# Row sums of multi-hot indices: half of them on TensorE in four column groups

**Trace summary.** The page is one execution under the profiler, slowest core; times in us unless marked ns, Lnnn a source line. Parts: engine busy times, 40 slices in busy tenths (PEclk is TensorE's granted clock), DMA queues, the critical chain, the costliest instruction groups (busy, mean ns, idle before and its releaser), DMA issues.

```text
span 138.3 us, 2181 instructions
## 1 busy us (share of the span) xinstructions
PE 104.5 (76%) x912; PEld 59.0 (43%) x912; DVE 110.5 (80%) x71; ACT 87.9 (64%) x92; POOL 5.0 (4%) x13
## 2 busy tenths in 40 slices
PE   0099999999949659569587595995995959799640
PEld 0056575666424324224234243652642434656330
DVE  0307399999987979879779788799999999989872
ACT  3365373775955957858659568586595699977000
POOL 8600000000000000000000000000000000000000
PEclk9999655899999999999999999999999999959995
DMA  4999999999999999999999999999999999994002
GB/s 128 412 429 427 427 431 427 427 432 432 426 432 432 432 432 437 437 415 437 432 432 424 427 421 418 427 427 427 421 432 427 415 421 412 414 399 174 0 0 76
DMA packets 4937, 52.80 MB, mean 382 GB/s; under 512 B 560, under 2 KB 1200, under 8 KB 1984
## 3 DMA queue, kind: packets, MB, share of 16 engines
q1 hardware_dynamic: 4784, 52.53, 90.3%
q10 hardware_dynamic: 144, 0.13, 0.3%
HBM read 52.01 MB, written 0.66 MB: 381 GB/s over the span
## 4 chain that ended last, share of the span: by engine, by line
DVE 47%; DMA 42%; PE 4%; issue 2%; SPq 1%; ACT 1%; DVEq 1%; ACTq 0%
DMA ring<-x_piece 42%; DVE running_movie L284 15%; DVE running_person L284 13%; DVE running_late L284 9%; DVE inverse L261 4%; PE emb_ps_person L306 3%; DVE running_company L284 2%; DVE divisor L260 1%; DVE is_zero L259 1%; PE movie_sum_ps L318 1%; ACT floats L241 1%; DVEq L283 1%; SPq L196 1%; PE emb_ps_movie L306 0%; DVE result_person L266 0%
## 5 line engine op out<-in xcount | busy, mean ns | idle before, releaser
L241 ACT CAST floats<-ring 128x1024 f32<-128x1024 int32 (+1 forms) x84 | 80.8, 1032 | 33.8 <-DMA ring<-x_piece 32.0
L284 DVE TENSOR_TENSOR running_person<-running_person,ring 128x2048 f32<-128x2048 f32 x23 | 52.7, 2292 | 10.2 <-DMA ring<-x_piece 8.9
L306 PE MATMUL emb_ps_person<-floats,ring 128*64 128x256 f32 x368 | 45.1, 396 | 12.9 <-ACT floats L241 12.9
L306 PEld LDWEIGHTS emb_ps_person<-floats,ring 128*64 128x64 f32 x368 | 23.9, 140 | 34.3 <-ACT floats L241 24.9
L306 PE MATMUL emb_ps_movie<-floats,ring 128*64 128x256 f32 x232 | 29.6, 405 | 5.0 <-ACT floats L241 4.9
L306 PEld LDWEIGHTS emb_ps_movie<-floats,ring 128*64 128x64 f32 x232 | 15.7, 143 | 17.7 <-ACT floats L241 11.4
L284 DVE TENSOR_TENSOR running_movie<-running_movie,ring 128x2048 f32<-128x2048 f32 x9 | 20.6, 2292 | 1.0
L284 DVE TENSOR_TENSOR running_late<-running_late,ring 128x1024 f32<-128x1024 f32 (+1 forms) x12 | 13.6, 1137 | 1.6
L284 DVE TENSOR_TENSOR running_company<-running_company,ring 128x2048 f32<-128x2048 f32 x4 | 9.2, 2293 | 1.8 <-DMA ring<-x_piece 1.6
L306 PE MATMUL emb_ps_person<-floats,head 128*64 128x256 f32 x20 | 4.8, 645 | 7.0 <-ACT floats L241 7.0
L306 PE MATMUL emb_ps_company<-floats,ring 128*64 128x256 f32 x64 | 8.0, 389 | 1.6 <-ACT floats L241 1.6
(11 more groups left out here) (62 smaller groups left out, 42.2 us busy)
## 6 DMA issues: line engine op xcount, KB each, us to landing
ring<-x_piece SPq DMA_DIRECT2D x18, 2304.0 KB, 22.3
head<-x_piece SPq DMA_DIRECT2D x2, 1152.0 KB, 6.8
ring<-x_piece SPq DMA_DIRECT2D x2, 1152.0 KB, 19.0
ring<-x_piece SPq DMA_DIRECT2D x1, 1728.0 KB, 18.4
ring<-x_piece SPq DMA_DIRECT2D x3, 576.0 KB, 15.3
mixed<-x_mixed SPq DMA_DIRECT2D x1, 640.0 KB, 6.4
ring<-x_piece SPq DMA_DIRECT2D x2, 288.0 KB, 15.7
out<-result_category SPq DMA_DIRECT2D x1, 128.0 KB, 14.5
```

Source lines behind the costliest of these rows:

```text
L241: nc.scalar.copy(unit_floats(u)[:, 0:n * BATCH], indices(i, c, n)).then_inc(converted, 1)
L284: nc.vector.tensor_tensor(total, total, indices(i, c, n), ALU.add).then_inc(summed, 1)
L306: last = nc.tensor.matmul(ps[h * FACTORS:(h + 1) * FACTORS, :], w, idx[:, h * HALF:(h + 1) * HALF], start=start, stop=stop)
```

**Timings so far.**

| what | value |
|---|---|
| time, median of 3 runs | 141.06 us (140.67 to 141.15) |
| the profiled execution | 140.06 us, span 138.3 us |
| PE / PEld busy | 104.5 us (76%) / 59.0 us (43%) |
| DVE busy | 110.5 us (80%) |
| ACT busy | 87.9 us (64%) |
| HBM read | 52.01 MB, 381 GB/s over the span |
| chain that ended last | DVE 47%, DMA 42%, PE 4% |

**Computes.**

```python
decades = _norm_rows(d @ W_dec, jnp.sum(d, axis=1))      # 12 indices
movies = m @ W_mov                                       # 7500
decades = _norm_rows(decades, jnp.sum(m, axis=1))
categories = _norm_rows(c @ W_cat, jnp.sum(c, axis=1))   # 32
persons = _norm_rows(p @ W_per, jnp.sum(p, axis=1))      # 12500
companies = _norm_rows(q @ W_com, jnp.sum(q, axis=1))    # 2500
# _norm_rows(emb, s): emb / s where s != 0, else emb
```

**Modification.** Each piece gets a split: a positive number is one addition on VectorE over so many chunks, a negative one so many chunks that TensorE sums itself, from their float32 copies. Ring slots up to the 17th are split 4 and 4. The last five slots (30 movie chunks, in place of three slots with 22) stay with VectorE and go into the late total, now four chunks wide. `sum_narrow` multiplies each of the four quarters of a chunk by a 128x32 block of ones into its own column group of 32, so a matrix's four quarter sums stand in 32 equal rows each (`narrow_ps`). VectorE copies that to `packed`; for persons and companies, `widen` spreads it with a selector (one row of ones per quarter) into the layout of `sum_ps` before; for movies one matmul makes the columns.

```diff
+HALVES = (4, -4)
+HEAD = [Piece(run_of(("person", 4)), (4,), "head_0"), Piece(run_of(("person", 1), ("company", 3)), (1, 3), "head_1")]
+RING = [[(run_of(("person", 8)), HALVES)] for _ in range(11)]
+RING += [[(run_of(("person", 4), ("company", 4)), HALVES)], [(run_of(("company", 8)), HALVES)],
+         [(run_of(("company", 4), ("movie", 4)), HALVES)]]
+RING += [[(run_of(("movie", 8)), HALVES)] for _ in range(3)]
 LATE_FROM = len(RING)
-RING += [[run_of(("movie", n)) for n in slot] for slot in ((6, 2), (4, 4), (2, 2, 1, 1))]
+RING += [[(run_of(("movie", sum(map(abs, split)))), split) for split in slot]
+         for slot in (((4, 2),), ((4, 1),), ((4, 1),), ((4,), (3,)), ((3,), (2,), (1,), (1,)))]
...
-    while _c < _p.n:
-        _name = _p.chunks[_c]
-        _n = min(2 if _late else GROUP, _p.chunks[_c:].count(_name))
-        _col = BATCH if _late and _i == N_PIECES - 1 else 0
-        ADDS.append((_i, "late" if _late else _name, _c, _n, _col))
-        _c += _n
+    for _n in _p.split:
+        if _n < 0:
+            DIRECT |= {(_i, _c + b) for b in range(-_n)}
+        else:
+            ADDS.append((_i, "late" if _late else _p.chunks[_c], _c, _n, 1 if _i == N_PIECES - 1 else 0))
+        _c += abs(_n)
...
-             "movie": UNITS_TO[max(a[0] for a in ADDS if a[1] == "movie")] + 2}
-FINISH_AFTER = {"category": 4, "person": adds_until("person") + 4, "company": adds_until("company") + 4}
+             "movie": UNITS_TO[max(a[0] for a in ADDS if a[1] == "movie")] + 2,
+             "late": UNITS_TO[N_PIECES - 3]}
+CONVERT_AFTER = {name: SUM_AFTER[name] + 4 for name in BIG}
+PACK_AFTER = {"person": adds_until("person") + 2, "company": adds_until("company") + 2, "movie": adds_until("movie") + 4}
+FINISH_AFTER = {"category": 6, "person": adds_until("person") + 3, "company": adds_until("company") + 3}
...
+                for name in BIG:
+                    if k + 1 == PACK_AFTER[name]:
+                        dve.wait_ge(narrow_summed[name], 1)
+                        nc.vector.tensor_copy(packed[name][:], narrow_ps[name]).then_inc(packed_copied[name], 1)
...
+            def sum_narrow(name, rows, idx, stop=False):
+                start = ("narrow", name) not in opened
+                opened.add(("narrow", name))
+                for j in range(QUARTERS):
+                    last = nc.tensor.matmul(narrow_ps[name][j * NARROW:(j + 1) * NARROW, :], rows[:, 0:NARROW],
+                                            idx[:, j * P:(j + 1) * P], start=start, stop=stop)
+                return last
...
             def sum_rows(name):
                 pe.wait_ge(summed, adds_until(name))
-                for c in range(GROUP):
-                    last = multiply(sum_ps[name], ones[:], running[name][:, c * BATCH:(c + 1) * BATCH],
-                                    stop=(c == GROUP - 1))
-                last.then_inc(row_sums, 1)
+                for b in range(BLOCKS):
+                    last = sum_narrow(name, ones, block_of(name, b), stop=(b == BLOCKS - 1))
+                last.then_inc(narrow_summed[name], 1)
+
+            def widen(name, before):
+                pe.wait_ge(packed_copied[name], 1)
+                pe.wait_ge(finished[before], 1)
+                for j in range(QUARTERS):
+                    h, k = divmod(j, 2)
+                    last = nc.tensor.matmul(sum_ps[name][h * FACTORS:(h + 1) * FACTORS, k * P:(k + 1) * P],
+                                            quarter_rows[:, j, :], packed[name][:], start=(k == 0), stop=(k == 1),
+                                            skip_group_check=True)
+                last.then_inc(row_sums, 1)
...
-                    if u == len(UNITS) - 1:
-                        pe.wait_ge(summed, len(ADDS) - 1)
-                        sum_by_quarter(movie_sum_ps, running["late"][:, 0:BATCH], ones[:, 0:1])
...
-                    last.then_inc(products if u < len(UNITS) - 1 else movie_done, 1)
...
+                    if (i, c) not in DIRECT:
+                        last.then_inc(products if u < len(UNITS) - 1 else movie_done, 1)
+                    elif u + 1 == UNITS_TO[i]:
+                        for v in range(FIRST_UNIT[i], u + 1):
+                            for b in range(UNIT):
+                                if (i, UNITS[v][1] + b) in DIRECT:
+                                    name = PIECES[i].chunks[UNITS[v][1] + b]
+                                    last = sum_narrow(name, ones, unit_floats(v)[:, b * BATCH:(b + 1) * BATCH])
+                            if (i, UNITS[v][1]) in DIRECT:
+                                last.then_inc(products, 1)
...
-            pe.wait_ge(summed, len(ADDS))
-            sum_by_quarter(movie_sum_ps, running["late"][:, BATCH:2 * BATCH], ones[:, 0:1], closes=True
-                           ).then_inc(row_sums, 1)
+                if u + 1 == SUM_AFTER["late"]:
+                    pe.wait_ge(summed, adds_until("late", 2))
+                    sum_by_quarter(movie_sum_ps, block_of("late", 3), ones[:, 0:1])
+                    sum_by_quarter(movie_sum_ps, block_of("late", 2), ones[:, 0:1])
+
+            pe.wait_ge(summed, adds_until("late", 0))
+            sum_by_quarter(movie_sum_ps, block_of("late", 0), ones[:, 0:1])
+            pe.wait_ge(summed, adds_until("late", 1))
+            sum_by_quarter(movie_sum_ps, block_of("late", 1), ones[:, 0:1], closes=True).then_inc(row_sums, 1)
```

More of the change, by code:

```diff
@@ L36 @@
 FLOAT_UNITS = 8
-GROUP = 4
+BLOCKS = 4
+NARROW = 32
 @dataclass
@@ L43 @@
     chunks: list
+    split: tuple
     home: str
@@ L71 @@
     _at = 0
-    for _chunks in _slot:
+    for _chunks, _split in _slot:
         if _at == 0:
             BEFORE_SLOT[len(PIECES)] = _i - SLOTS
-        PIECES.append(Piece(_chunks, "ring", _i, _at))
+        PIECES.append(Piece(_chunks, _split, "ring", _i, _at))
         _at += len(_chunks) * CHUNK
@@ L95 @@
 ADDS_TO = {}
+DIRECT = set()
 for _i, _p in enumerate(PIECES):
@@ L98, with adds_until @@
     _c = 0
-    while _c < _p.n:
-        _name = _p.chunks[_c]
-        _n = min(2 if _late else GROUP, _p.chunks[_c:].count(_name))
-        _col = BATCH if _late and _i == N_PIECES - 1 else 0
-        ADDS.append((_i, "late" if _late else _name, _c, _n, _col))
-        _c += _n
+    for _n in _p.split:
[4 more added lines that the diff above has]
+        _c += abs(_n)
+    assert _c == _p.n
     ADDS_TO[_i] = len(ADDS)
-def adds_until(name):
-    return max(k + 1 for k, a in enumerate(ADDS) if a[1] == name)
+def adds_until(name, block=0):
+    return max(k + 1 for k, a in enumerate(ADDS) if a[1] == name and a[4] <= block < a[3] + a[4])
 def units_until(name):
@@ L137, in build @@
         floats = sb("floats", [P, FLOAT_UNITS, UNIT * BATCH])
-        running = {name: sb(f"running_{name}", [P, GROUP * BATCH]) for name in BIG}
-        running["late"] = sb("running_late", [P, 2 * BATCH])
+        running = {name: sb(f"running_{name}", [P, BLOCKS * BATCH]) for name in (*BIG, "late")}
         ones = sb("ones", [P, FACTORS])
+        quarter_rows = sb("quarter_rows", [P, QUARTERS, FACTORS])
+        packed = {name: sb(f"packed_{name}", [P, P]) for name in BIG}
         decade_rows = sb("decade_rows", [P, 1])
-        movie_rows = sb("movie_rows", [P, 1])
+        movie_rows = sb("movie_rows", [P, NARROW])
         is_zero = sb("is_zero", [P, HALF])
@@ L149, in build @@
         emb_ps = {name: psum(f"emb_ps_{name}", HALF) for name in BIG}
-        sum_ps = {name: psum(f"sum_ps_{name}", HALF) for name in ("person", "company")}
+        narrow_ps = {name: psum(f"narrow_ps_{name}", P) for name in BIG}
         category_ps = psum("category_ps", 2 * HALF)
-        emb_ps["category"], sum_ps["category"] = category_ps[:, 0:HALF], category_ps[:, HALF:2 * HALF]
-        decade_ps = psum("decade_ps", QUARTERS * (FACTORS + 1))
+        emb_ps["category"] = category_ps[:, 0:HALF]
+        sum_ps = {name: category_ps[:, HALF:2 * HALF] for name in ("category", "person", "company")}
+        decade_ps = psum("decade_ps", QUARTERS * (FACTORS + 2))
         decade_emb_ps = decade_ps[:, 0:QUARTERS * FACTORS].rearrange("p (j f) -> p j f", j=QUARTERS)
         decade_sum_ps = decade_ps[:, QUARTERS * FACTORS:QUARTERS * (FACTORS + 1)]
-        movie_sum_ps = psum("movie_sum_ps", QUARTERS)
+        movie_sum_ps = decade_ps[:, QUARTERS * (FACTORS + 1):QUARTERS * (FACTORS + 2)]
         loaded = [sem(f"loaded_{i}") for i in range(N_PIECES)]
@@ L165, in build @@
         summed = sem("summed")
+        narrow_summed = {name: sem(f"narrow_summed_{name}") for name in BIG}
+        packed_copied = {name: sem(f"packed_copied_{name}") for name in BIG}
         row_sums = sem("row_sums")
@@ L218, in _ @@
             nc.gpsimd.memset(movie_rows[:], 1.0).then_inc(masks_set, 1)
-            pool.wait_ge(masks_set, 3)
+            nc.gpsimd.memset(quarter_rows[:], 0.0).then_inc(masks_set, 1)
+            pool.wait_ge(masks_set, 4)
             nc.gpsimd.memset(decade_rows[0:A_CATEGORY, :], 1.0).then_inc(masks_set, 1)
```

(44 more changed lines are left out.)

**Predicted.** The input stream bounds the middle and VectorE's 9 us backlog the end; without it VectorE ends near 124.7, TensorE near 126, the store at 130.3 us, 8 us off the span: 133.3 us from 141.06, between 131 and 138.5.

**Effect.** Run time went down by 2.6%.

The changed kernel takes 137.24 us (median of 4 runs, 137.15 to 137.55); the kernel before, measured beside it, 141.09 us. The ratio is 0.9737, 95% interval 0.9713 to 0.9762: 3.85 us or 2.6% faster. The prediction was 133.3 us, between 131 and 138.5. The profiled execution took 137.55 us with a span of 135.8 us; that of before, 140.06 us, was one of the short ones of its kernel, so the two spans (138.3 and 135.8) differ by less than the medians.

The account below looks back on a forecast made before the run.

Parts of the forecast that it names:

- the size of these arrears: End of the kernel: VectorE's backlog of additions behind the input, 9 us, was to go, leaving about 1.5 us.
- The stream bounds the middle, VectorE's arrears the end: Between 40 and 70 us full DMA engines pace slots at about 5.5 us; at the end VectorE adds until 134.1 us.
- The last data land near 123 us: End of the input: the stream was taken to dry up near 123 us, while VectorE added until 134.1.
- VectorE's last addition ends 1.5 us behind the last landing: Last 30 chunks: added at some 0.6 us each while arriving at 0.69, without arrears beforehand, ending near 124.7 us.
- TensorE needs 0.25 to 0.49 us for a narrow sum: Four more chunks a slot on TensorE: between a quarter us and an embedding's 0.49 each, 4.9 to 5.9 us a slot.
- column groups one after another: Rival on TensorE: narrow sum about 0.9 us, over 7.4 us a slot, ring runs dry, about 160 us; slower given 0.11.
- The ring (the five input slots) hides TensorE's extra work from the stream: Middle: TensorE at worst 0.4 us over the period, 7 us over 17 slots, which five ring slots can hide.
- From VectorE's last addition to the end: Tail: VectorE ends near 124.7, TensorE near 126; two sets of quarter sums bring 127, inversion and store 130.3 us.
- it took TensorE to end later than VectorE: Late chunks: TensorE wins most back but keeps 1 to 2 us of arrears, ending near 126 us; VectorE near 124.7.
- its 8 us off the median: Final step: span end moves from 138.3 to 130.3 us; this 8 us, off the median of 141.06, gives 133.3.

**Why the prediction was right in its direction and too low in its time.**

The main cause of the measured 3.85 us is that VectorE carries fewer arrears (additions still to be done when the input has landed) to the end: its last addition ends 3.8 us behind the last landing instead of 7.8. With VectorE adding both halves of each slot again, in the otherwise changed kernel, it took 140.44 us, not clearly different from the kernel before (ratio 0.9973, 0.9939 to 1.0008): 3.2 of the 3.85 us are gone, and the other 0.65 are not clear of the noise. Of VectorE's 37 us less work nearly all became waiting for the input stream (49.6 us of it after the change, 10.5 before), because the stream paces the middle at 429 to 431 GB/s in both kernels.

The step of the prediction that failed is the size of these arrears, and with it the landing that they are counted from. In us of the profiled executions:

| | last landing | VectorE's last addition ends | behind the landing | span |
|---|---|---|---|---|
| before, as the forecast took it | 123.2 | 134.1 | 10.9 | 138.3 |
| before, measured | 126.3 | 134.1 | 7.8 | 138.3 |
| after, forecast | 123.2 | 124.7 | 1.5 | 130.3 |
| after, measured | 128.1 | 131.9 | 3.8 | 135.8 |
| both halves back on VectorE, measured | 126.4 | 134.3 | 7.9 | 139.2 |

The forecast had 9.4 us of arrears go; 4.0 went, and 1.8 of these were lost again because the last landing came later. The remaining 0.3 us between the spans of before and after (138.3 and 135.8) is the shorter tail behind the last addition.

Point by point:

- *The stream bounds the middle, VectorE's arrears the end.* Right: with both halves back, VectorE's arrears are those of the kernel before again, and so, within the noise, is the time.
- *The last data land near 123 us.* Wrong, and the largest error. 123 was read from falling GB/s and from the start of ScalarE's last row. That row begins with the landing of a piece that has six more chunks behind it: 1728 KB at 430 GB/s, 4 us. The last signal of the last load came at 126.3 us, so 3.1 us of arrears that the forecast wanted to remove were never there. After the change it came at 128.1, a further 1.8 us for which the forecast had no term. This shifts the whole sum by 4.9 us.
- *VectorE's last addition ends 1.5 us behind the last landing.* Wrong: at 131.9 us, nearly 4 us behind. Two rates were compared, 0.6 us a chunk for the additions and 0.69 for the landings, and the start was left out. The first of the last 30 chunks land six at once, at 111.3 us, and find VectorE in the companies' 3.1 us finish until 112.5: 1.2 us. The 30 additions then take 19.4 us, 0.65 a chunk, against 16.9 us from that first landing to the last: 2.5 us more. With the finish put one addition earlier, into idle time, the kernel took 136.41 us, 0.83 less.
- *TensorE needs 0.25 to 0.49 us for a narrow sum (a chunk's row sums with 32 columns of ones).* The mechanism was right, the lower bound nearly exact: 0.25 us. The rival, column groups one after another at 0.9 us and 160 us in all, is refuted by that 0.25 us. The Trainium skill, "TensorEngine Tiling (Array Packing)", section Available Configurations, lists a 128x32 arrangement of four tiles, and under Key Properties says that different tiles can load and multiply in parallel; the trace agrees with 32 such products in 1.01 us.
- *The ring (the five input slots) hides TensorE's extra work from the stream.* Its time, yes; but the work had a cost for which the forecast has no term. With the narrow sums left out, the kernel took 136.02 us, 1.22 less, and the last slot that VectorE and TensorE share landed at 105.4 us instead of 107.1, the last load at 126.3 instead of 128.1. Giving the slots back before the sums changed nothing (137.17 us), so their holding is not the cause. The landing is late because one of its sixteen signals is: fifteen were there at 105.6 us, the sixteenth at 107.1, after the ninth of the packets by which TensorE's longer program is loaded (12 in all instead of 7, 0.20 MB instead of 0.11). Each packet before it had delayed another signal by about 1.5 us; this one fell on a signal that was late already. 1136 instructions on GpSimd that nothing waits for, put in place of the sums, delayed one signal in the same way, packet by packet, and made the kernel 4.3 us slower than without either. That the whole 1.22 us comes from the late landings, and none of it from TensorE's shorter work, is not shown.
- *From VectorE's last addition to the end.* The forecast's sum left 5.6 us between them (124.7 to 130.3), since it took TensorE to end later than VectorE; measured were 3.9 us, which gives 1.7 back.

In all 4.9 us from the landing (128.1 for 123.2, which is 124.7 less 1.5), 2.3 from the arrears (3.8 for 1.5), less 1.7 behind them: 5.5 us, the difference between the span forecast, 130.3 us, and the profiled one, 135.8. The forecast time misses by less, 3.9 us, mostly because it took its 8 us off the median (141.06 us) while the trace that it read was of a shorter execution (140.06); 141.06 less 8.0 is also 133.1 and not 133.3. That 137.24 us lies inside the stated range does not make the sum right: of 7.8 us forecast, 3.85 came. A floor lies close below: with 4 of the last 30 additions left out VectorE ended 1.9 us earlier, but the time fell only to 136.51 us, since TensorE's last products, which wait for the last conversions, end near 130.5 us.

**What to carry to other kernels.**

Work taken off an engine that keeps step with a stream buys only the arrears that it carries into the last stage: read from the trace when the last stage's first input lands and when the engine takes it up, and move what stands in between. Where arrival and work differ by 0.69 to 0.65 us a piece, arrears at the start of a stage are still there at its end. Read the last landing from the last piece of all, adding the bytes behind the last wait that shows, not from where a slice's rate falls (here 3 us too early). When a landing is late and no load was issued late, look at the signals of the load one by one: here one share of sixteen was late, behind a packet of program.

**What the runs showed of the hardware.**

More instructions held back an input stream that nothing else slowed. In the trace of every kernel, each 16 KB packet of TensorE's program while the full slots stream, about 1.05 us long, is followed by one of the sixteen landing signals of the loads coming about 1.5 us later (1.0 to 1.7) from then on. The first eight packets delay different signals, and a load, complete with its last signal, by one such step only. The ninth, in all four kernels with five more packets than before, put a second step on a signal that was late already, and the slot was complete 1.2 to 1.7 us later than without the sums. The nine packets that 1136 more instructions on GpSimd brought, 8 KB and 0.3 to 0.4 us long, all fell on the same signal: the landings came every 6.1 to 6.9 us instead of 5.5 while the instructions ran, though the bytes moved stayed at 425 GB/s. The signals carry no engine's name in the trace, so that each stands for one DMA engine, shared by program and input, is inferred.

The Trainium skill, "Runtime: NRT & Kernel Launch", section Instruction fetch mechanics, says that a sequencer fetches its program in 16 KiB blocks over a DMA queue of its own, at a cost that is mostly hidden. The block agrees with the 12 packets of 16 KB on queue q8 (GpSimd's on q14 are of 8 KB); that the cost is mostly hidden does not agree with the steps above, which are longer than the packets.
